# Two-layer graph kernel: four output blocks in four banks, degree factors folded into B, u kept on chip

**Profile.** One profiled execution on the slowest core, in us unless ns is written; L12 is line 12 of the kernel. 1 busy time (PEld: TensorE's weight loads), 2 busy tenths in 40 slices (PEclk: granted clock), 3 DMA queues, 4 the chain that ended last, 5 costly groups with the idle time before them and its releaser, 6 DMA issues.

```text
span 550.6 us, 8455 instructions
## 1 busy us (share of the span) xinstructions
PE 526.7 (96%) x2606; PEld 275.9 (50%) x2606; DVE 317.8 (58%) x438; ACT 186.2 (34%) x296; POOL 69.1 (13%) x152
## 2 busy tenths in 40 slices
PE   4999997999999998999999999999899999999996
PEld 4888744646547443444444443444344444444455
DVE  3898876767788887888887778760121121121121
ACT  2555976737559563222223222320001001001000
POOL 1563020010110312000000000000001001001001
PEclk8999998999999999999999999999899999999999
DMA  5920264182371553423423433435111111211211
GB/s 202 408 115 1 78 251 170 39 332 88 137 301 46 188 183 103 113 78 113 114 78 112 139 108 98 139 107 163 48 39 53 62 38 48 66 38 44 70 39 38
DMA packets 51617, 63.15 MB, mean 115 GB/s; under 512 B 2960, under 2 KB 35728, under 8 KB 49552
## 3 DMA queue, kind: packets, MB, share of 16 engines
q1 hardware_dynamic: 50960, 60.83, 33.1%
q0 software_dynamic: 640, 2.10, 1.0%
HBM read 52.43 MB, written 10.49 MB: 114 GB/s over the span
## 4 chain that ended last, share of the span: by engine, by line
PE 61%; DMA 13%; DVE 11%; issue 6%; ACT 5%; POOL 2%; SPq 1%; DVEq 0%; POOLq 0%; ACTq 0%
PE ps L1056 27%; PE ps L1015 11%; PE ps L1034 9%; DMA sa<-in_adj_dram 7%; PE ps L971 5%; PE ps L981 4%; DVE bb L829 3%; ACT bb L498 2%; DVE sa L736 2%; PE ps L1071 2%; DMA bb<-x_scratch 1%; DMA xe<-in_x_dram 1%; DMA parb<-in_L_gnn_act_alpha_dram 1%; DMA u_scratch<-x1t 1%; PE ps L957 1%
## 5 line engine op out<-in xcount | busy, mean ns | idle before, releaser
L1034 PE MATMUL ps<-nat,bb 128*128 128x512 f16 x768 | 167.6, 379 | 4.7 <-DVE bb L829 4.7
L1034 PEld LDWEIGHTS ps<-nat,bb 128*128 128x128 f16 x768 | 73.8, 98 | 98.3 <-DVE bb L829 8.5
L707 DVE SCALAR_TENSOR_TENSOR ts<-ps,c,xe 128x512 f32<-128x512 f32 x31 | 23.2, 749 | 143.3 <-PE ps L1056 133.5
L1015 PE MATMUL ps<-q_u,at_hi 128*128 128x512 f16 x256 | 97.7, 382 | 0.7 <-DVE at_lo L698 0.5
L1015 PE MATMUL ps<-q_u,at_lo 128*128 128x512 f16 x256 | 97.5, 381 | 0.0
L437 ACT ACTIVATE x1t<-ts,rv 128x512 f32<-128x512 f32 x31 | 25.1, 810 | 185.2 <-POOL rv L359 185.2
L1056 PE MATMUL ps<-nat,at_hi 128*128 128x512 f16 x240 | 71.4, 379 | 2.3 <-DMA nat<-u_scratch 2.3
L1056 PE MATMUL ps<-q_u,at_hi 128*128 128x512 f16 x240 | 72.7, 385 | 0.0
L498 ACT ACTIVATE bb<-sa,bsc 128x1024 f16<-128x1024 f32 x32 | 36.7, 1147 | 78.1 <-DVE sa L742 39.4
L728 DVE SCALAR_TENSOR_TENSOR sa<-at_hi,inv_a,sa 128x1024 f32<-128x1024 f32 (+1 forms) x32 | 41.0, 1282 | 19.6 <-DMA sa<-in_adj_dram 19.4
L698 DVE SCALAR_TENSOR_TENSOR at_lo<-ps,s_a,at_hi 128x512 f16<-128x512 f32 (+1 forms) x64 | 45.7, 745 | 8.0 <-ACT at_hi L424 6.0
(11 more groups left out here) (108 smaller groups left out, 469.5 us busy)
## 6 DMA issues: line engine op xcount, KB each, us to landing
nat<-in_adj_dram SPq DMA_DIRECT2D x16, 1024.0 KB, 8.0
sa<-in_adj_dram SPq DMA_DIRECT2D x32, 512.0 KB, 4.0
xe<-in_x_dram SPq DMA_DIRECT2D x16, 256.0 KB, 5.2
x_scratch<-x1t SPq DMA_DIRECT2D x16, 256.0 KB, 2.7
xe<-x_scratch SPq DMA_DIRECT2D x16, 256.0 KB, 2.7
out_dram<-x1t SPq DMA_DIRECT2D x16, 256.0 KB, 2.0
at_hi<-in_x_dram SPq DMA_DIRECT2D x3, 1024.0 KB, 11.9
bb<-x_scratch SPq DMA_DIRECT2D x12, 256.0 KB, 3.5
```

Source lines behind the costliest of these rows:

```text
L1015: mm = nc.tensor.matmul(ps[:, OUT + j % 2, :], a[:, k, bass.ts(S * J + j, P)], q_sb[:, k, :], start=(k == 0 and a is at_hi), stop=(k == NB ...
L1034: mm = nc.tensor.matmul(ps[:, OUT + parity, :], bb[:, h, a, kk, :], z[:, k, t, :], start=(k == 0 and a + t == 0), stop=(k == NB - 1 and a ...
```

**Old kernel.**

| | value |
|---|---|
| median of three runs | 550.37 us (549.57 to 550.74) |
| the profiled execution's own time | 552.33 us |
| its span | 550.6 us |
| TensorE busy | 526.7 us (96%), 2606 matmuls and transposes |
| VectorE busy | 317.8 us (58%) |
| ScalarE busy | 186.2 us (34%) |
| GpSimd busy | 69.1 us (13%) |
| mean granted TensorE clock | 0.983 |
| DMA | 63.15 MB |

**Computes.**

```python
# x (2048, 512) f32, adj (2048, 2048) f32, weight (512, 512) f32
w_q = quant3((w - mean(w)) / std(w))                  # integers in -7..7, times a scale
s   = relu(quant4(x) @ w_q)
x1  = layernorm(x + adj @ quant4(s))                  # rows of 512
A   = (adj + adj.T) * 0.5 + I
dinv = rowsum(A) ** -0.5                              # 0 where the sum is not positive
x2  = layernorm(x1 + (adj @ (dinv[:, None] * (A) * dinv[None, :])) @ x1)   # computed as adj @ (... @ x1)
```

**Change tried.**

- Stage 2: the first group runs all four output blocks side by side in four banks, the contraction block outermost; the later groups run one block after the other over four banks. Transposes of the next group are put at fixed places between matmuls. The loops are unrolled.
- Adjacency rows of the next group are loaded after the last transpose and the row sums of the one before; at the third and fourth group other waits stand ahead of them in the queue. Row maxima and sums always run over whole rows.
- Stage 3: four output blocks stand in four banks. B is built for a pair of row blocks over 512 columns, and its rows are scaled by dinv, so z is x1 itself (scaled by 2^11 through the epsilon) in two float16 parts, made when x1 is made and stored; it is only loaded again.
- u stays on chip: eight blocks in `q_u`, four in `z`'s place, four in a buffer from which one copy on the chip brings them over.
- The four parameters are loaded to one partition and spread by a matmul with ones.

```diff
+            def load_nat(S, j):
+                if S > 0:
+                    sp.wait_ge(tb_ready, S * NB)
+                    sp.wait_ge(rs_done, (S - 1) * J + j + 1)
+                sp.dma_start(nat[:, j, :], adj_rows[S * J + j]).then_inc(ld_nat[j], 16)
...
+            def load_z(k):
+                sp.wait_ge(tb_ready, NS * NB)
+                sp.wait_ge(rs_done, NB)
+                sp.wait_ge(st_z[k % 2], 16 * (k // 2) + 16)
+                sp.dma_start(z[:, k, :, :], z_d[k]).then_inc(ld_z[k], 16)
+            def load_pair(n):
+                if n >= 2:
+                    sp.wait_ge(b_done, 2 * (n - 1))
+                else:
+                    sp.wait_ge(s1_ready, NB)
+                G, p = n // H, n % H
+                sp.dma_start(sa[:, n % 2, :, :], adj_pair[p, :, :, G * F:(G + 1) * F]).then_inc(ld_sa[n % 2], 16)
...
+                load_nat(1, j)
+            load_x(2)
+            load_x(3)
+            for j in range(J):
+                load_nat(2, j)
+            store(0)
+            store(1)
+            load_x(4)
+            store(2)
+            load_x(5)
+            store(3)
+            load_pair(0)
+            load_pair(1)
+            load_x(6)
+            store(4)
+            load_x(7)
+            store(5)
+            load_x(8)
+            store(6)
+            for j in range(J):
+                load_nat(3, j)
...
+            load_pair(2)
...
+            for n in range(4, NP):
+                load_pair(n)
+            sp.wait_ge(u_free, NZD)
+            sp.wait_ge(u_ready, NB)
+            sp.dma_start(z[:, H:NZD, :, :], ust).then_inc(ld_ust, 16)
+            sp.wait_ge(ld_ust, 16)
             for i in range(2):
...
+            at_high(0, *range(4, NB))
+            for j in range(J):
+                sum_rows(1, j)
+            at_high(1, *range(NB))
+            x1_out(0)
+            x1_out(1)
+            for j in range(J):
+                sum_rows(2, j)
+            at_high(2, 0, 1, 2)
+            x1_out(2)
...
+            x1_out(14)
+            x1_out(15)
+            for n in range(2, NP):
+                b_high(n)
+                G, p = n // H, n % H
+                if G > 0 and 1 <= p < 1 + J:
+                    u_high(J * (G - 1) + p - 1)
+            for i in range(NB - J, NB):
+                u_high(i)
...
+            def b_low(n):
+                for kk in range(2):
+                    k = 2 * (n % H) + kk
+                    dve.wait_ge(bh_done, 2 * n + kk + 1)
+                    nc.vector.scalar_tensor_tensor(out=bb[:, n % 2, 1, kk, :], in0=sa[:, n % 2, kk, :],
+                                                   scalar=dk[:, k:k + 1], in1=bb[:, n % 2, 0, kk, :], op0=ALU.mult,
+                                                   op1=ALU.subtract).then_inc(b_done, 1)
...
+            at_low(0, *range(4, NB))
+            for j in range(J):
+                row_max(1, j)
+            largest(1)
+            scales(1)
+            at_low(1, *range(NB))
+            moments(0)
+            moments(1)
+            for j in range(J):
+                row_max(2, j)
+            largest(2)
+            moments(2)
+            scales(2)
+            at_low(2, 0, 1, 2)
+            moments(3)
+            at_low(2, 3, 4, 5, 6)
...
+            at_low(2, 11, 12, 13, 14, 15)
+            moments(6)
+            moments(7)
+            for j in range(J):
+                row_max(3, j)
+            largest(3)
+            moments(8)
+            scales(3)
+            at_low(3, 0, 1, 2)
...
+            b_low(0)
+            b_low(1)
+            moments(12)
+            add(2)
+            moments(13)
+            add(3)
+            moments(14)
+            moments(15)
+            for n in range(2, NP):
+                G, p = n // H, n % H
+                if n >= 4:
+                    add(n)
+                if G > 0 and 2 <= p < 2 + J:
+                    u_low(J * (G - 1) + p - 2)
+                b_low(n)
+            for i in range(NB - J, NB):
...
+                mm.then_inc(s1_ready, 1)
+            def turn(S, *ks):
+                for k in ks:
+                    T = S * NB + k
+                    if T >= 4:
+                        pe.wait_ge(at_done, T - 3)
+                    if T == 3:
+                        pe.wait_ge(xl_done, NB - 1)
+                    if TB + k % 4 == spread_bank(S) and k < 4:
+                        pe.wait_ge(rmx_all, S + 1)
+                    for j in range(J):
+                        if k == 0:
+                            pe.wait_ge(ld_nat[j], 16 * S + 16)
+                        mm = nc.tensor.transpose(ps[:, TB + k % 4, j * P:(j + 1) * P], nat[:, j, k * P:(k + 1) * P],
+                                                 ident[:, :])
+                    mm.then_inc(tb_ready, 1)
 
             turn_x(0)
             keep_warm(WARM // 10)
...
+            for k in range(NB):
+                if k < 5:
+                    turn(0, *range(7 + 2 * k, min(9 + 2 * k, NB)))
+                if k == 9:
+                    turn(1, 0, 1)
+                if k == 10:
+                    turn(1, 2)
+                if k == 11:
+                    spread(1)
+                if k >= 12:
+                    turn(1, *range(3 * (k - 11), 3 * (k - 10)))
+                pe.wait_ge(at_done, k + 1)
+                pe.wait_ge(q_done, k + 1)
+                if k == 0:
+                    pe.wait_ge(s1_free, NB)
+                for m in range(J):
+                    times_q(m, k)
+            turn(1, 15)
+            def group(S, when):
                 for j in range(J):
-                    pe.wait_ge(out_free, N2 + S * J + j - 1)
                     for k in range(NB):
+                        at = when.get((j, k))
+                        if at is not None:
+                            if at == 2:
+                                turn(S + 1, 2)
+                                spread(S + 1)
+                            else:
+                                turn(S + 1, at)
                         if j == 0:
...
+                            pe.wait_ge(at_done, S * NB + k + 1)
+                        times_q(S * J + j, k)
+            def places(steps):
+                return {divmod(s, NB): k for k, s in enumerate(steps)}
+            group(1, places([30, 33, 42, 46, 48, 49, 50, 52, 53, 54, 56, 57, 58, 60, 61, 62]))
+            group(2, places([20, 22, 28] + list(range(32, 58, 2))))
+            group(3, {})
+            def times_z(n):
+                G, p = n // H, n % H
+                for kk in range(2):
+                    k = 2 * p + kk
+                    pe.wait_ge(b_done, 2 * n + kk + 1)
+                    if G == 0:
+                        if k < NZD:
+                            pe.wait_ge(ld_z[k], 16)
+                        else:
+                            pe.wait_ge(zl_done, k + 1)
+                    for j in range(J):
+                        i = J * G + j
+                        if k == 0:
+                            if G == 1:
+                                pe.wait_ge(x2_free, NZD + j + 1)
+                            elif G > 1:
+                                pe.wait_ge(u_free, i - 2 * J + 1)
                         for a, t in ((0, 0), (0, 1), (1, 0)):
-                            mm = nc.tensor.matmul(ps[:, OUT + parity, :], bb[:, h, a, kk, :], z[:, k, t, :],
...
                                                   start=(k == 0 and a + t == 0), stop=(k == NB - 1 and a == 1))
...
+            pe.wait_ge(at_done, NS * NB)
+            for n in range(NP):
+                times_z(n)
...
+            pe.wait_ge(u_free, NZD)
+            for k in order[:H]:
+                for b in range(J):
+                    times_u(b, [k], ps[:, y_bank(b), :], full, x5_ready)
+            for b in range(J):
+                times_u(b, order[H:], ps[:, y_bank(b), :], full, x5_ready)
+            for b in range(J, NB - 1):
+                if b < 2 * J:
+                    pe.wait_ge(u_free, NB)
+                else:
+                    pe.wait_ge(x5_free, b - J + 1)
+                times_u(b, order, ps[:, y_bank(b), :], full, x5_ready)
```

More of the change, by code:

```diff
@@ L247, in _ @@
[L247 to L276, removed]
@@ L307, in _, with load_x @@
[L307 to L310, removed]
+            def load_nat(S, j):
[3 more added lines that the diff above has]
+                sp.dma_start(nat[:, j, :], adj_rows[S * J + j]).then_inc(ld_nat[j], 16)
+            def load_x(m):
+                if m >= 2:
+                    sp.wait_ge(x2_free, m - 1)
+                else:
+                    sp.wait_ge(s1_ready, NB)
+                sp.dma_start(xe[:, m % 2, :], x_blk[m]).then_inc(ld_xe[m % 2], 16)
@@ new lines, in load_pair @@
+            def load_pair(n):
+                if n >= 2:
+                    sp.wait_ge(b_done, 2 * (n - 1))
+                else:
+                    sp.wait_ge(s1_ready, NB)
+                G, p = n // H, n % H
```

(209 more changed lines are left out.)

801 lines of the change are left out of this document (293 added, 508 removed).

**Effect.** The edit cost 9.3% of the run time.

The changed kernel takes 601.45 us (599.78 to 603.06) against 550.04, a ratio of 1.0933 with a 95% interval of 1.0901 to 1.0966. It is 51 us slower. The profiled execution took 601.43 us, with a span of 599.6 us and a mean granted clock of 0.974. The kernel before was run again beside the experiments, and its level moves by some us: a median of 553.98 (548.22 to 555.54) beside the first four and of 549.53 beside the last two. So experiments are compared by their ratios to it. For the first four these have an interval of about 0.8% or 4 us to either side, and the difference of the medians and that of the profiled spans are given beside them.

A forecast was written before the change was run, and what follows sets the result against it. TensorE sets the end, with 2048 unchanged matmuls of about 438 us, so only stalls and low clock can be won: 18 us of gains less 11 of late-row stalls, 7 net, giving 543 us, range 532 to 552.

The forecast's parts named there:

- The step that failed: Stage 3: waits on B of 4.7 us fall by perhaps 4, since two pairs, 48 matmuls, are ready beforehand.
- The rival that I named for a slower kernel: Stage 3: VectorE paces it above 5.3 us a pair against TensorE's 5.1; about 555 us, chance of slower 0.13.
- The rival's other half: Stage 2: the fourth group's stall also drops the clock, so the kernel ends slower; chance of slower 0.13.
- The late rows: Stage 2: rows of groups three and four land after their first transposes are due, stalls of 3 and 8 us.
- 11 us in the sum: Stage 2: the stalls of 3 and 8 us for late rows, taken off the 18 us of gains.
- u kept on chip: u no longer goes through memory: 2.3 us of waiting and 1.8 of clock, all 4 us go.
- The parameters loaded to one partition: Kernel start: the parameter load to 128 partitions becomes a small one, an estimated gain of 3 us.
- The row maximum of the second group: Second group: it held TensorE 3.6 us and the low clock cost 3.4; of these 7, 4 us come back.
- z made early: Start of stage 3: it no longer starts behind a scaling pass, a gain of 3 us.

The follow-up runs named there:

- the first four: Edits of the changed kernel: B-piece count corrected, 571.0 us; load queue reordered, 592.73; transposes later, moments earlier, 595.94; count, places and earlier third-pair cast together, 561.14.
- the last two: Edits of the changed kernel: adjacency rows of groups two to four not loaded, 588.28 us; the same with the B-piece count corrected, 556.99 us.

**Why the prediction was wrong.**

I forecast 543 us, 7 us faster; the kernel took 601.45, 51 slower, far outside the range of 532 to 552.

**What makes it slower: a count.** In stage 3 ScalarE may overwrite a piece of B once TensorE has used it. TensorE raises that count for every piece but the last of each group of four output blocks, where it raises another one. ScalarE's wait takes no notice, so one of four buffered pieces is lost with each finished group. In the last group no piece is ready ahead, and cast, subtraction and 12 matmuls follow one another, 4.36 us a piece where 12 matmuls take 2.57: that group lasts 69.4 us, where 41.1 would do. With the count corrected and nothing else changed, the kernel took 571.0 us and was 1.0327 of the kernel before, where it had been 1.0933; that is 33 of the 51 us, with an uncertainty of some 5. The same correction in a kernel that does not load the adjacency rows of groups two to four took it from 588.28 to 556.99 us, 31.3 us.

**The step that failed** was that the waits on B would fall by perhaps 4 us, since two pairs are ready before stage 3. The two pairs were ready, and TensorE did their 48 matmuls without a wait, but that says nothing of the pairs behind them. I took the buffers that are declared, four pieces, for the buffers in use. The waits rose from 4.7 to 33.3 us: 5.9 directly behind the two pairs, and 25 in the last group. The whole diff holds both the wait and the conditional count, and I read neither against the other.

**The rival that I named for a slower kernel**, 555 us, had the direction and missed the size by 46 us. It said that VectorE paces stage 3 at over 5.3 us a pair. Its additions and subtractions make 4.06, so it needed 1.2 us of exposed cast, for which I had no row; a cast takes 0.72. With the count corrected, TensorE is busy for all of the last 99.8 us of stage 3, and VectorE for 77.55 of them. VectorE keeps up. The rival's other half, that the stall of the fourth group's rows drops the clock, did happen, as the next paragraph has it.

**The late rows: right in mechanism, too small.** I said that the adjacency rows of groups three and four land after TensorE comes to their transposes, at a cost of 3 and 8 us. It does wait for them, 0.8 us in the third group's place and 10.6 in the fourth's. The timeline of the kernel after (start, length, engine, idle before) shows the four loads of the last group issued at 155.5 us, TensorE at the transposes by 156.7, and the rows landing one after another, the last at 168.5:

```profile
155.54 2.04 SPq L228 DMA_DIRECT2D nat<-in_adj_dram  x4
...
160.82 0.30 PE L930 MATMUL ps<-ident,nat 128*128 128x128 f32 x1 [4.14 <-DMA nat<-in_adj_dram]
...
163.19 0.47 PE L930 MATMUL ps<-ident,nat 128*128 128x128 f32 x1 [2.07 <-DMA nat<-in_adj_dram]
...
165.68 0.47 PE L930 MATMUL ps<-ident,nat 128*128 128x128 f32 x1 [2.01 <-DMA nat<-in_adj_dram]
...
168.49 0.47 PE L930 MATMUL ps<-ident,nat 128*128 128x128 f32 x1 [2.34 <-DMA nat<-in_adj_dram]
```

The terms that were mis-sized: 11 us in the sum, against 16.2 us by which stage 3 starts earlier when the rows of groups two to four are not loaded at all (207.6 in place of 223.8). I had left out the second group, for whose rows TensorE waits 3.4 us, and the clock that falls in such waits: it averages 0.74 over 160 to 180 us. The queue has a large part in it. With only the loads of groups three and four moved ahead of three small loads and one store that wait for layernorms, stage 3 starts 9.4 us earlier, and the kernel took 592.73 us, a ratio of 1.0735. Without the rows the whole kernel came to 588.28 us, a ratio of 1.0716, 12 us less.

**The gains.** u kept on chip was to give 4 us; stage 4 to the end is 4.3 us shorter (171.3 against 175.6) and its matmuls run without a wait. That step held, as far as the traces show; no run put u back alone. The parameters loaded to one partition were to give 3 us. TensorE's wait for the weight statistics behind them fell from 3.9 to 0.5 us, but the first matmul of stage 1 starts only 0.7 us earlier, at 17.4 in place of 18.1 us, and the window of 10 to 20 us still shows a clock of 0.74, where it was 0.70. What else holds the start was not tried. The row maximum of the second group was to give back 4 us. Its wait of 3.6 us is gone, but TensorE now waits 3.4 us there for the rows themselves, and with no rows to wait for it waits 4.2 us for the maximum again. z made early was to give 3, but the traces show no wait ahead of stage 3 that it could take away: in the kernel before, the first product of stage 3 starts at 202.8 us, 0.2 after the last one of stage 2. In the kernel after, TensorE stands for 5.9 us at the third pair of stage 3, because ScalarE, in its order, casts that pair behind the last layernorms.

With the count corrected and the rows left out together, the kernel is at 556.99 us, 1.0138 of before: two causes account for 44 of the 51 us. The last 7 us are placed by the trace alone, and only for the most part: a wait of 6.7 us at the third pair of stage 3, where the kernel before has 4.7 us in seven waits, and 3.5 us of waiting for output banks that a layernorm has to empty, where it has none. No run took either away alone, so their shares stay open.

**What to carry to other kernels.**

Count the raises of every semaphore against the numbers that are waited for, at the first use and at the last: a count that lags is correct in its results and grows into a loss only late in a loop, so it shows as a stretch that slows from group to group while every engine has time to spare. When two or more engines each idle for the other and the period is the sum of their durations, look for the wait that allows no overlap before blaming the busiest of them. And a buffer that is loaded again has to be free one landing time, here 12.5 to 14 us for 4 MB from the first issue to the first use of the last part, ahead of its next use; shifting the use later only pays as far as the evictions behind it keep up.

**What was not expected.**

- The queue's order of three small loads and one store was worth 9 to 11 us in this kernel (592.73 us against 601.45; 1.0735 against 1.0933 by the ratios), more than the length of these transfers, 2.1 to 2.7 us each: a load queued behind one that waits for a layernorm inherits that wait.
- The kernel with the corrected count waits 7.1 us near the start of stage 3, and the granted clock falls to 0.50 in this wait and stays there for 4 us of matmuls behind it. In the kernel after, a wait of 2.40 us is followed by a clock of 0.54 from 107 to 110.6 us, while 1.6 us waits repeated every 4.36 us left it at 1.00 for 69 us.
- Two of VectorE's 32 additions of `at_lo` over 128x1024 took 2.06 and 2.11 us, where the median is 1.285. In the kernel after, both ran beside GpSimd work, at 227 to 229 and at 199 to 201 us; in the first stretch GpSimd's subtraction of 128x512 took 1.69 us, where others take 1.16. What they contend for was not tried.
